# A graph layer on one core: the scaled sum ahead of the candidate's tanh on ScalarE, its count ahead of the candidate's input on VectorE, the low sum ahead of the spread on TensorE

## The chip, the cores and the metric

One Trainium2 chip, one of its cores. The metric is the device time of one execution in microseconds (us). Times come as the median of several runs of the same kernel; one further execution is recorded by the profiler, and all durations below come from that one.

## What is computed

A graph network layer over 50,000 nodes of 256 features and 75,000 edges, wrapped in a residual and a second normalization:

```python
h = jnp.concatenate([x[row], x[col]], axis=-1)
msgs = jax.nn.silu(h @ W1.T + b1) @ W2.T + b2
agg = jax.ops.segment_sum(msgs, row, num_segments=n_nodes)
agg = agg / (cnt + 1e-08)          # cnt: how many messages a node has
gi = agg @ w_ih.T + b_ih
gh = x @ w_hh.T + b_hh
r = jax.nn.sigmoid(i_r + h_r)      # i_*, h_*: thirds of gi and gh
z = jax.nn.sigmoid(i_z + h_z)
n = jnp.tanh(i_n + r * h_n)        # the candidate
x_new = (1.0 - z) * n + z * x
return gamma * (x_new - mu) / jnp.sqrt(var + 1e-05) + beta
...
x = _layernorm(x + layer(x))
```

## The kernel before

The nodes are cut into 391 tiles of 128. A first stage (about 930 us) multiplies all nodes by the halves of `W1` and sorts the edges into a table. The second stage, which the change touches, walks over the 391 tiles and does all the rest. No planner orders it: each engine has a hand-written list of pairs (offset, stage), and in step c it runs for each pair, in the order of the list, that stage for tile c + offset. The first ten steps are written out, then a hardware loop runs six steps per pass (`XS`), and some steps follow. Every engine takes its instructions strictly in the order of its list, and a wait holds all that is behind it on that engine.

The stages that matter here, by tile and line of the second stage:

- POOL, in a step: `gather` (two indirect loads of neighbour rows, L1278, for tile c+2), `message_low` (L1291, tile c: the part of the messages that the rounded copy leaves out), two small ones for the norms (L1306, L1311), `differ` (L1285, tile c-1: x minus the candidate; it waits for the candidate), and in every third step `fetch_slot` (a small copy, L1270).
- TensorE (PE): `transpose_mean` (L989, tile c-1), `hidden_gates` (tile c), `input_gates` (tile c-1), `sum_high` (L976, tile c), `spread_first` (L966, L967, tile c+1), `sum_low` (L981, tile c; it waits for `message_low`), `spread_second` (L966, L967), `hidden_candidate`, `transposes` (L919, L921). The gate products run in a helper, L932.
- VectorE (DVE), at the end of a step: `reset_gate` (L1136, tile c-1), `candidate_input` (L1143, tile c-1), `number` (L1172, tile c: the count of the finished sum plus 1e-8; it waits for `sum_low`), `inverse` (L1176, its reciprocal), `add_destinations` (L1120), `add_beta`, `residual` (L1202, tile c-3).
- ScalarE (ACT), at the end of a step: `gates` (L1048, tile c-1), `candidate` (L1072, tile c-1: the tanh, into `cand`), `scale_sum` (L1079, tile c: the sum times its inverse, into `mean`). At the start of the next step `mean_high` (L1025) waits for `transpose_mean`, which waits for `scale_sum`.

So `mean` of tile c is made in step c, and PE turns it first thing in step c+1.

Of the kernel before, what the change touches and what calls it, by code (L numbers as in the profile page):

```python
# [36 lines left out]
NT = -(-N // P)  # L37
# [30 lines left out]
def build(nc, x, src, dst, W1, b1, W2, b2, w_ih, w_hh, b_ih, b_hh, gamma, beta, out):  # L68
    ctx = ExitStack()
    with ctx:  # L70
# [86 lines left out]
        with ExitStack() as tmp:  # L157
# [19 lines left out]
            with nc.Block() as block:  # L177
# [60 lines left out]
                @block.tensor  # L238
                def _(pe):
                    pe.wait_ge(const_made, 2)  # L240
                    for n, (loaded, _, _, blocks) in enumerate(banks_of):
                        pe.wait_ge(loaded, 16)
                        for b, (raw, o, col) in enumerate(blocks):
                            last = nc.tensor.transpose(banks[n][:, b * P:(b + 1) * P], raw[:, o, col:col + P], ident[:, :])
                        last.then_inc(w_transposed, 1)

                @block.scalar
                def _(act):
                    act.wait_ge(rows_ready, 2)
                    nc.scalar.activation(c_high[:, :], c_row[:, :], ACT.Copy).then_inc(rows_high, 1)  # L250
                    for n, (_, target, col, _) in enumerate(banks_of):
                        act.wait_ge(w_transposed, n + 1)
                        if target is None:
                            nc.scalar.activation(flat(wih_t)[:, col:col + 512], banks[n][:, :], ACT.Copy)
                        else:
                            nc.scalar.activation(flat(target[0])[:, col:col + 512], banks[n][:, :], ACT.Copy).then_inc(w_high, 1)
# [396 lines left out]
        with ExitStack() as tmp:  # L653
# [171 lines left out]
            def run(eng, stages, lo, hi):  # L825
                def step(u, c):
                    for off, stage in stages:
                        if c + off >= 0 and (c >= LO and not isinstance(u, int) or c + off < NT):
                            stage(u, c + off)
                for c in range(lo, LO):  # L830
                    step(0, c)
                with eng.Fori(0, LOOPS) as u:
                    for c in range(LO, LO + XS):
                        step(u, c)
                for c in range(HI, hi):
                    step(0, c)
# [36 lines left out]
            with nc.Block() as block:  # L873
# [36 lines left out]
                def _(pe):  # L910
# [99 lines left out]

                    pe.wait_ge(rows_placed, 96)
                    with pe.If(rounds["PE"] <= FAST):
                        run(pe, ((-1, transpose_mean), (0, hidden_gates), (-1, input_gates), (0, sum_high), (1, spread_first), (0, sum_low), (1, spread_second),
                                 (0, hidden_candidate), (2, transposes)), -2, NT + 1)
                    with pe.Else():
                        in_turn(pe, (transposes, spread_first, spread_second, hidden_gates, sum_high, sum_low, further,
# [3 lines left out]
                def _(act):  # L1020
# [73 lines left out]
                        nc.scalar.activation(m_msg[:, :], m_pre[:, :], ACT.Silu).then_inc(S["m_silu_done"], 1)  # L1094

                    with act.If(rounds["ACT"] <= FAST):
                        run(act, ((-1, mean_high), (1, x_high), (1, copy_sel_t), (0, silu), (-5, second_norm), (2, widen_sel), (0, put_n), (-1, gates), (-1, candidate), (0, scale_sum)), -2, NT + 5)
                    with act.Else():
                        in_turn(act, (widen_sel, put_n, x_high, copy_sel_t, silu, further, scale_sum, mean_high, gates, candidate,
                                      second_norm), further)  # L1100
# [2 lines left out]
                def _(dve):  # L1103
# [145 lines left out]
                    with dve.If(rounds["DVE"] <= FAST):  # L1249
                        run(dve, ((-1, mean_low), (-5, shift_row), (-4, residual_stats), (-4, residual_stats_there),  # L1250
                                  (-2, gated_difference), (-4, residual_moments), (2, select), (-2, new_state), (1, x_low),
                                  (-2, state_stats), (-2, state_stats_there), (-3, norm_gamma), (-2, state_moments),
                                  (-1, reset_gate), (-1, candidate_input), (0, number), (0, inverse),
                                  (1, add_destinations), (-1, add_beta), (-3, residual)), -2, NT + 5)
                    with dve.Else():
                        in_turn(dve, (select, x_low, add_destinations, further, number, inverse, mean_low, reset_gate,
# [124 lines left out]
```

## Time and profile before

| | |
|---|---|
| median of 3 runs | 3450.36 us (3434.79 to 3455.89) |
| profiled execution | 3457.28 us, its span 3455.6 us |
| PE busy | 3354.5 us (97%) |
| PE weight loads busy | 2985.8 us (86%) |
| DVE busy | 3040.9 us (88%) |
| POOL busy | 2579.8 us (75%) |
| ACT busy | 2368.5 us (69%) |
| granted clock of PE, mean | 0.995 of 2.4 GHz |
| DMA, mean | 150 GB/s |

Busy time of matmuls is modelled at their ends, so 97% doesn't say that PE is at its peak. The span has one execution's instructions from first to last; 1.7 us of the profiled execution's time lie around it. The second stage takes from about 930 us to the end.

### The profile page before, as it was taken

To read this page: it belongs to the slowest core of one execution; us is meant where nothing else is said; L and a number is where in the kernel's file an instruction comes from. 1 tells how busy PE (TensorE), PEld (TensorE's weight loads), DVE (VectorE), ACT (ScalarE), POOL (GpSimd) and SP (SyncE) were. 2 spreads that over 40 slices of the span, in tenths; PEclk is the share of its full clock that TensorE was granted. 3 is DMA by queue.
4 is the path that set the end of the run, shared out by engine and by line. 5 is a ranking of instruction groups with operands and counts; after the bars stand their busy time and mean duration, and the time that the engine had idled before them with its cause. 6 is when DMAs were issued, how large, how long until landed. Compare 5 with 4: busy or idle time off the path is not lost.

```text
span 3455.6 us, 90153 instructions
## 1 busy us (share of the span) xinstructions
PE 3354.5 (97%) x22746; PEld 2985.8 (86%) x22747; DVE 3040.9 (88%) x10198; ACT 2368.5 (69%) x5982; POOL 2579.8 (75%) x3189
## 2 busy tenths in 40 slices
PE   6999999999899999999999999999999999999998
PEld 5888888888688888888888888888888888888887
DVE  5888888888589989999999999998999999999998
ACT  4666666666477777777777777777777777777776
POOL 3666666666577778777777877877787777877876
PEclk9999999999899999999999999999999999999999
DMA  5666666666434334443434334443443444443432
GB/s 168 240 237 240 234 237 238 243 233 235 165 119 124 121 118 127 121 125 118 124 121 124 122 120 124 124 124 120 126 124 121 121 125 124 122 124 121 126 120 89
DMA packets 271310, 517.69 MB, mean 150 GB/s; under 512 B 55334, under 2 KB 157766, under 8 KB 258856
## 3 DMA queue, kind: packets, MB, share of 16 engines
q1 hardware_dynamic: 214984, 414.38, 36.4%
q0 software_dynamic: 56288, 102.89, 10.0%
q8 instruction: 14, 0.23, 0.0%
q14 instruction: 24, 0.20, 0.0%
HBM read 311.44 MB, written 205.62 MB: 150 GB/s over the span
## 4 chain that ended last, share of the span: by engine, by line
PE 64%; DVE 4%; issue 2%; ACT 1%; POOL 1%; DMA 0%; SPq 0%; ACTq 0%; DVEq 0%; POOLq 0%
PE bank L932 43%; PE bank L989 5%; PE bank L981 2%; PE bank L967 2%; PE bank L966 2%; PE bank L976 2%; PE bank L995 2%; PE bank L919 2%; DVE sb_sel L1128 2%; PE bank L998 1%; PE bank L921 1%; ACT sb_mh L1025 1%; DVE sb_stats L1160 0%; ACT sb_mean L1079 0%; DVE sb_cand_in L1143 0%
## 5 line engine op out<-in xcount | busy, mean ns | idle before, releaser
L1278 POOL DMA_INDIRECT sb_got<-xb_rows,sb_slot x782 | 789.0, 1009 | 195.2 <-issue 192.2
L630 POOL DMA_INDIRECT edge_table<-sb_pay,sb_index x586 | 574.8, 981 | 196.4 <-issue 187.3
L932 PE MATMUL bank<-sb_whh,sb_xh 128*128 128x512 f32 (+1 forms) x3128 | 711.6, 350 | 0.0
L932 PE MATMUL bank<-sb_wc,sb_mh 128*128 128x512 f32 (+1 forms) x3128 | 682.1, 340 | 0.0
L932 PEld LDWEIGHTS bank<-sb_wc,sb_mh 128*128 128x128 f32 x3128 | 507.4, 188 | 88.8
L1291 POOL TENSOR_TENSOR sb_msg_l<-sb_msg,sb_msg_h 128x512 fp32r<-128x512 f32 x391 | 510.0, 1304 | 25.8 <-ACT sb_msg L1041 12.9
L932 PEld LDWEIGHTS bank<-sb_whh,sb_xh 128*128 128x128 f32 x3128 | 479.4, 189 | 41.3 <-issue 5.1
L1072 ACT ACTIVATE sb_cand<-sb_cand_in 128x256 f32<-128x256 f32 x391 | 163.5, 418 | 379.2 <-DVE sb_cand_in L1143 379.2
L932 PE MATMUL bank<-sb_wc,sb_ml 128*128 128x512 f32 (+1 forms) x1564 | 401.8, 338 | 0.0
L932 PE MATMUL bank<-sb_whh,sb_xl 128*128 128x512 f32 (+1 forms) x1564 | 400.6, 337 | 0.0
L1285 POOL TENSOR_TENSOR sb_diff<-sb_xs,sb_cand 128x256 f32<-128x256 f32 x391 | 286.1, 732 | 125.2 <-ACT sb_cand L1072 125.2
L1025 ACT ACTIVATE sb_mh<-bank 128x384 fp32r<-128x384 f32 x391 | 192.2, 491 | 260.7 <-PE bank L989 260.7
L1311 POOL TENSOR_TENSOR sb_rstd<-sb_arg,sb_columns 128x2 f32<-128x2 f32 (+1 forms) x393 | 284.6, 724 | 30.8
L548 DVE CUSTOM_DVE_ANT_0 sb_scratch<-bank,sb_onehot 128x392 f16<-128x392 f32 x586 | 304.8, 557 | 0.0
L932 PEld LDWEIGHTS bank<-sb_wc,sb_ml 128*128 128x128 f32 x1564 | 266.9, 188 | 36.5
L408 PE MATMUL bank<-sb_w1b,sb_xt_high 128*128 128x256 f32 x1564 | 297.9, 313 | 0.4 <-DVE sb_xt_low L555 0.4
L494 ACT ACTIVATE sb_rows<-bank 128x256 f32<-128x256 f32 x391 | 150.3, 384 | 212.7 <-PE bank L408 212.6
L932 PEld LDWEIGHTS bank<-sb_whh,sb_xl 128*128 128x128 f32 x1564 | 266.6, 188 | 33.5
L1106 DVE TENSOR_TENSOR sb_ml<-bank,sb_mh 128x256 fp32r<-128x256 f32 x391 | 166.2, 425 | 141.1 <-ACT sb_mh L1025 141.1
L1120 DVE TENSOR_TENSOR sb_pre<-bank,sb_got 128x512 f32<-128x512 f32 x391 | 270.4, 692 | 4.7 <-PE bank L967 3.3
L561 DVE TENSOR_TENSOR sb_parts<-bank,sb_parts 128x256 fp32r<-128x256 f32 x391 | 165.9, 424 | 115.1 <-ACT sb_parts L501 106.2
L1038 ACT ACTIVATE sb_msg_h<-sb_pre 128x512 fp32r<-128x512 f32 x391 | 252.5, 646 | 0.0
(148 smaller groups left out, 9432.0 us busy)
## 6 DMA issues: line engine op xcount, KB each, us to landing
sb_part<-xa_rows SPq DMA_DIRECT2D x390, 256.0 KB, 3.1
xa_rows<-sb_parts SPq DMA_DIRECT2D x97, 1024.0 KB
sb_xs<-in_x_dram SPq DMA_DIRECT2D x390, 128.0 KB, 2.0
out_dram<-sb_out_sb SPq DMA_DIRECT2D x390, 128.0 KB, 2.4
sb_x<-in_x_dram SPq DMA_DIRECT2D x97, 512.0 KB
xb_rows<-sb_rows SPq DMA_DIRECT2D x97, 512.0 KB, 2.7
sb_got<-xb_rows,sb_slot POOLq DMA_INDIRECT x782, 3.5
edge_table<-sb_pay,sb_index POOLq DMA_INDIRECT x586
```

Of the source, the lines that this page charges most:

```text
L408: last = nc.tensor.matmul(row_bank[q % 2][:, 0:D], xt[:, q % 2, d, :], w[:, d, :], start=False, stop=(n == 5), skip_group_check=True)
L548: nc.vector.tensor_tensor_reduce(out=scratch[:, half, :], in0=rank_bank[half][:, 0:NW], in1=onehot[:, q, half, :], scale=1.0, scalar=0.0, ...
L630: pool.indirect_dma_start(table, bass.IndirectOffsetOnAxis(ap=index[:, c % 2, n:n + 1], axis=0), pay[:, c % 2, n:n + 1], None, bounds_chec ...
L932: mm = nc.tensor.matmul(bank, left(k), right[:, k, a:z], start=first and n == 0, stop=last and n == 5, skip_group_check=put)
L989: last = nc.tensor.transpose(b_mean[:, k * P:(k + 1) * P], mean[:, c % 2, k * P:(k + 1) * P], ident[:, :])
L1025: nc.scalar.activation(mh[:, c % 2, :], b_mean[:, 0:3 * P], ACT.Copy).then_inc(S["mh_done"], 1)
L1038: nc.scalar.activation(msg_h[:, c % 2, :, 0:D], rows_of_pre, ACT.Silu).then_inc(S["silu_h_done"], 1)
L1120: nc.vector.tensor_tensor(pre[:, c % 2, :], b_pre[:, :], got[:, c % 3, :], ALU.add).then_inc(S["pre_ready"], 1)
L1278: pool.indirect_dma_start(got[:, c % 3, r * D:(r + 1) * D], None, xb_rows, bass.IndirectOffsetOnAxis(ap=slot[:, (c // GROUP) % 2, r, c % G ...
L1285: nc.gpsimd.tensor_tensor(diff[:, c % 2, :], xs[:, c % XS, :], cand[:, c % 2, :], ALU.subtract).then_inc(S["diff_done"], 1)
L1291: nc.gpsimd.tensor_tensor(msg_l[:, c % 2, :, :], msg[:, :, :], msg_h[:, c % 2, :, 0:D].bitcast(F32), ALU.subtract).then_inc(S["msg_l_done" ...
L1311: nc.gpsimd.tensor_tensor(rstd[:, c % 3, k], arg[:, c % 3, k], columns[:, 0:2][:, k], ALU.pow).then_inc(S["rstd_done"], 1)
```

## The change

On ScalarE `scale_sum` runs ahead of `candidate`. On VectorE `number` runs ahead of `candidate_input`; `inverse` stays behind it. On TensorE `sum_low` runs ahead of `spread_first`, so that both spreads stand together behind it. Nothing is added or removed, and no wait is changed. The lists for the other branch (`Else`, for tables with more rounds) are as before.

```diff
                     with pe.If(rounds["PE"] <= FAST):
-                        run(pe, ((-1, transpose_mean), (0, hidden_gates), (-1, input_gates), (0, sum_high), (1, spread_first), (0, sum_low), (1, spread_second),
+                        run(pe, ((-1, transpose_mean), (0, hidden_gates), (-1, input_gates), (0, sum_high), (0, sum_low), (1, spread_first), (1, spread_second),
                                  (0, hidden_candidate), (2, transposes)), -2, NT + 1)
...
                     with act.If(rounds["ACT"] <= FAST):
-                        run(act, ((-1, mean_high), (1, x_high), (1, copy_sel_t), (0, silu), (-5, second_norm), (2, widen_sel), (0, put_n), (-1, gates), (-1, candidate), (0, scale_sum)), -2, NT + 5)
+                        run(act, ((-1, mean_high), (1, x_high), (1, copy_sel_t), (0, silu), (-5, second_norm), (2, widen_sel), (0, put_n), (-1, gates), (0, scale_sum), (-1, candidate)), -2, NT + 5)
...
                                   (-2, state_stats), (-2, state_stats_there), (-3, norm_gamma), (-2, state_moments),
-                                  (-1, reset_gate), (-1, candidate_input), (0, number), (0, inverse),
+                                  (-1, reset_gate), (0, number), (-1, candidate_input), (0, inverse),
                                   (1, add_destinations), (-1, add_beta), (-3, residual)), -2, NT + 5)
```

## Rows read from the trace of the kernel before

**Rows 1.** Chain of waits in one step: start us, us held, what holds it.
```profile
2005.24 0.22 PE bank L919 x2
...
2005.57 0.41 PE bank L989 x3
```

**Rows 2.** PE's waits, 1000 to 3400 us: us in total, times, longest.
```profile
PE bank L989 <- ACT sb_mean L1079: 27.6, 32, 0.9
```

**Rows 3.** The line of scale_sum: ns min/median/max, first and last start.
```profile
L1079 ACT ACTIVATE sb_mean<-bank,sb_inv x391: 457/459/480, 938.6 to 3437.8; 128x258 f32<-128x258 f32 x196
```

**Rows 4.** Timeline of ACT (start us, us taken, line, tiles): tanh and scaled sum.
```profile
2004.60 0.42 ACT L1072 ACTIVATE sb_cand<-sb_cand_in 128x256 f32<-128x256 f32 x1 [0.98 <-DVE sb_cand_in L1143]
2004.92 0.46 ACT L1079 ACTIVATE sb_mean<-bank,sb_inv 128x258 f32<-128x258 f32 x1
...
2011.19 0.46 ACT L1079 ACTIVATE sb_mean<-bank,sb_inv 128x258 f32<-128x258 f32 x1
```

**Rows 5.** Timeline of PE's weight loads in the same step.
```profile
2003.54 0.19 PEld L966 LDWEIGHTS bank<-sb_part,sb_sel_t 128*128 128x128 f32 x1
...
2003.78 0.30 PEld L981 LDWEIGHTS bank<-sb_msg_l,sb_sel 128*128 128x128 f32 x2
...
2005.43 0.31 PEld L989 LDWEIGHTS bank<-sb_ident,sb_mean 128*128 128x128 f32 x3
```

**Rows 6.** Timeline of DVE in the same step.
```profile
2004.14 0.42 DVE L1143 SCALAR_TENSOR_TENSOR sb_cand_in<-sb_u_sb,bank 128x256 f32<-128x256 f32 x1
...
2004.48 0.15 DVE L1172 TENSOR_SCALAR sb_inv<-bank 128x1 f32<-128x1 f32 x1
...
2004.66 0.16 DVE L1176 RECIPROCAL sb_inv<-sb_inv 128x1 f32<-128x1 f32 x1
2004.77 0.69 DVE L1120 TENSOR_TENSOR sb_pre<-bank,sb_got 128x512 f32<-128x512 f32 x1
...
2005.71 0.48 DVE L1202 SCALAR_TENSOR_TENSOR sb_o_sb<-sb_g_sb,sb_rstd,sb_xbeta 128x256 f32<-128x256 f32 x1
```

**Rows 7.** Timeline of POOL: differ and message_low, one pair of each kind of step.
```profile
2005.09 0.73 POOL L1285 TENSOR_TENSOR sb_diff<-sb_xs,sb_cand 128x256 f32<-128x256 f32 x1 [0.35 <-ACT sb_cand L1072]
...
2008.36 1.30 POOL L1291 TENSOR_TENSOR sb_msg_l<-sb_msg,sb_msg_h 128x512 fp32r<-128x512 f32 x1
...
2011.36 0.73 POOL L1285 TENSOR_TENSOR sb_diff<-sb_xs,sb_cand 128x256 f32<-128x256 f32 x1 [0.35 <-ACT sb_cand L1072]
2012.04 0.19 POOL L1270 COPY sb_slot<-sb_slots 128x12 int32 x1
...
2014.70 1.20 POOL L1291 TENSOR_TENSOR sb_msg_l<-sb_msg,sb_msg_h 128x512 fp32r<-128x512 f32 x1
...
2025.12 0.73 POOL L1285 TENSOR_TENSOR sb_diff<-sb_xs,sb_cand 128x256 f32<-128x256 f32 x1 [0.34 <-ACT sb_cand L1072]
...
2028.44 1.49 POOL L1291 TENSOR_TENSOR sb_msg_l<-sb_msg,sb_msg_h 128x512 fp32r<-128x512 f32 x1
...
2031.59 0.73 POOL L1285 TENSOR_TENSOR sb_diff<-sb_xs,sb_cand 128x256 f32<-128x256 f32 x1 [0.22 <-ACT sb_cand L1072]
2032.27 0.46 POOL L1270 COPY sb_slot<-sb_slots 128x12 int32 x1
...
2035.23 1.20 POOL L1291 TENSOR_TENSOR sb_msg_l<-sb_msg,sb_msg_h 128x512 fp32r<-128x512 f32 x1
```

**Rows 8.** Timeline of a step in which message_low was late, four engines.
```profile
1285.73 1.19 POOL L1291 TENSOR_TENSOR sb_msg_l<-sb_msg,sb_msg_h 128x512 fp32r<-128x512 f32 x1
...
1286.98 0.30 PEld L981 LDWEIGHTS bank<-sb_msg_l,sb_sel 128*128 128x128 f32 x2 [1.19 <-POOL sb_msg_l L1291]
...
1287.71 0.17 DVE L1176 RECIPROCAL sb_inv<-sb_inv 128x1 f32<-128x1 f32 x1
...
1287.91 0.48 ACT L1079 ACTIVATE sb_mean<-bank,sb_inv 128x258 f32<-128x258 f32 x1 [0.97 <-DVE sb_inv L1176]
```

**Rows 9.** Timeline of DVE: a select that took long.
```profile
2014.20 1.76 DVE L1128 TENSOR_SCALAR sb_sel<-sb_lane,sb_slot 128x128 f16<-128x128 f16 x2
```

## The prediction

> **What bounds the kernel now.** I read the page's chain of waits first, then PE's waits, then one step of six on the timeline, engine by engine. The first stage is not touched. In the second, the chain runs on PE nearly all the time, so a step costs what PE needs for it plus what PE waits. The 391 scaled sums start between 938.6 and 3437.8 us [rows 3], so the mean step is (3437.8 - 938.6) / 390 = 6.41 us. A plain step, from one scaled sum to the next, is 2011.19 - 2004.92 = 6.27 us [rows 4].
>
> PE waits at one place that the change aims at, the transposes of the mean, L989. In the profile's view of waits it does so 32 times for 27.6 us, up to 0.9 us a time [rows 2]. But it also waits a little in every plain step: the scaled sum ends at 2004.92 + 0.46 = 2005.38 and L989's weights load at 2005.43 [rows 4, 5]. Three transposes there hold the chain for 0.41 us, where two like them at L919 take 0.22, which makes 0.33 for three [rows 1]: some 0.08 us of a plain step is this wait. The 32 long ones come from steps like the one with the select of 1.76 us [rows 9], which makes everything behind it on DVE late.
>
> The reader is to see a second thing, which no wait of PE shows. POOL waits 0.35 us for the tanh before each `differ` [rows 7], then goes on to the gathers and to `message_low` of the next step, on which PE's `sum_low` depends. Today that costs nothing: in the plain step `message_low` ends at 2008.36 + 1.30 = 2009.66 [rows 7], and `sum_low` loads its weights one step after 2003.78, at about 2003.78 + 6.27 = 2010.05 [rows 4, 5], 0.39 us later.
>
> **The change, part by part.** No instruction is added; the cost is in order alone.
>
> TensorE: `sum_low` is ahead of two matmuls that took 2003.78 - 2003.54 = 0.24 us [rows 5]. It can start 0.24 us earlier if `message_low` is there (its margin falls from 0.39 to 0.15). The spread moves back by as much; its reader, `add_destinations`, starts on DVE after `inverse` anyway, at 0.
>
> VectorE: `number` was 0.34 us behind `candidate_input` (2004.14 to 2004.48), `inverse` 0.18 behind `number` [rows 6]. Now `number` comes first, then `candidate_input`, then `inverse`. The distance from `number` to the next instruction is not in the trace; the nearest row is the other one-column operation, `inverse`, with 2004.77 - 2004.66 = 0.11 [rows 6]. So from `number` to `inverse` it is 0.11 + 0.34 = 0.45 us, 0.27 more than now. Queued behind the wait of `number` for `sum_low` are `candidate_input`, and then the tanh, `differ` and all of POOL.
>
> ScalarE: `scale_sum` goes first. In a first step this makes `mean` earlier by about 0.15 us: `number` can start where `candidate_input` did, so `inverse` ends about 0.1 us earlier and the tanh is out of the way. The tanh then starts only after `scale_sum`. From tanh to the next instruction ACT needs 0.32 of 0.42 us [rows 4], so with the same overlap of about 0.1 `scale_sum`, of 0.46, costs 0.36.
>
> Now everything stands in one ring, which closes once per step: tanh, `differ`, gathers, `message_low`, `sum_low`, `number`, `candidate_input`, `inverse`, `scale_sum`, tanh. Before, the tanh did not wait for `number` or `scale_sum` of its step. A ring that closes in one step sets the least length of a step, so its length is the sum that counts.
>
> - `differ` start to `message_low` end. Of six steps (one pass of the loop) three are plain, 2009.66 - 2005.09 = 4.57 [rows 7]. Those with a fetched slot take 2014.70 + 1.20 - 2011.36 = 4.54 and 2035.23 + 1.20 - 2031.59 = 4.84, the one ahead of the loop's turn 2028.44 + 1.49 - 2025.12 = 4.81. The mean is (3 x 4.57 + 4.54 + 4.84 + 4.81) / 6 = 4.65 us.
> - `message_low` end to `scale_sum` start. A step in which `message_low` was late shows it with no slack: 1287.91 - (1285.73 + 1.19) = 0.99 us over PE's `sum_low`, `number` and `inverse` [rows 8]. With `candidate_input` between the last two it is 0.99 + 0.27 = 1.26.
> - `scale_sum` start to tanh start 0.36, tanh 0.42, tanh end to `differ` 2005.09 - 2005.02 = 0.07 [rows 4, 7]: 0.85 us.
>
> Together 4.65 + 1.26 + 0.85 = 6.76 us, more than the 6.27 of a plain step and the 6.41 of the mean one. In the ring POOL comes later against DVE's work, and `message_low` took 1.30 or 1.49 where it began early and 1.20 where it began late [rows 7]; at 1.20 throughout, the mean falls by (3 x 0.10 + 0.29) / 6 = 0.10, to 6.66. I take the middle, 6.71. PE then waits about 0.4 us a step, at L981 for POOL instead of at L989. The selects' long steps go away inside it, since DVE and PE have slack and the late `message_low` no longer meets the select.
>
> The trace shows the ring's pieces but not the ring. Bounds: every gap between engines overlapped and `message_low` short gives about 6.52 (6.66 less 0.07 and two overlaps of some 0.04); the meeting of POOL and DVE below gives 6.98. The loads of x wait for `differ` of five steps before and the gathers are used a step later (5 us); both have room for 0.5 us, so they cost nothing.
>
> The sum: (6.71 - 6.41) x 391 = +117 us. On the profiled execution's 3457 us that makes 3574; the median of the runs lies 7 us lower, so I forecast 3567 for it, +3.4%.
>
> **The meeting of POOL and DVE.** `residual` starts 2005.71 - 2004.66 = 1.05 us after `inverse` [rows 6]. In the new order `differ` starts after `inverse` by 1287.91 - 1287.71 = 0.20 [rows 8], plus 0.85: also 1.05. The small POOL copy behind `differ`, which falls into `residual`'s time, took 0.19 us in one kind of step and 0.46 in the other [rows 7], so I read 0.27 as what POOL loses when it comes second there. `residual` and `differ` both read two tiles of SBUF. If `differ` comes second and is held alike, the ring is 6.71 + 0.27 = 6.98. The Trainium skill, "SBUF — State Buffer", section "Who interferes with whom", says that a VectorE instruction with two SBUF inputs and a GpSimd one that reads SBUF exclude each other for the whole instruction, whichever is first. By it `differ` in second place waits for all of `residual` (0.48 us measured), and the sum would be up to 6.71 + 0.48 = 7.2 us a step; in first place it waits for nothing, and the sum stays. The trace agrees that the second is held, but shows 0.27 for it, not 0.48.
>
> **The rivals.**
> - The ring is longer by that meeting: 6.98 us a step, (6.98 - 6.41) x 391 = +223, about 3673. For it: the two meet within 0.02 us. Against: where they tie, `differ` first costs only DVE, which has slack. Chance 0.13.
> - The ring is hidden or shorter than I count: the late-step price of 0.99 holds waits of its own, or instructions overlap, and the ring is 6.4 to 6.5. Then the time is within 1%, about 3465. Against: the ring would have to be 0.2 us under its rows. Chance 0.10.
> - The other side: the change does what the PE view promises. It decides where the ring is under about 6.19 us. Then the 0.08 us of each step and the 32 waits go: -(0.08 x 391) - 28 = -59, about 3391. For it: L989 is the only long wait of PE [rows 2]. Against: it needs POOL to be 0.5 us faster. Chance 0.05.
> - My forecast, a ring of 6.6 to 6.85 us (3525 to 3622): chance 0.60; between it and its neighbours 0.12, all but a little of it slower.
>
> **How the numbers follow.** About 1% (35 us) is what a measurement here can tell from no change. Faster by more than that is the third rival, 0.05; within it the second, 0.10; slower the rest, 0.85. The range of 3505 to 3650 leaves out the faster rival, most of the one within 1% and half of the longest ring, together about 0.2.
>
> **What would show it.** After, PE's waits must have L981 on `message_low` of POOL in nearly every step, 0.3 to 0.5 us each, and few or none at L989. POOL's `differ` waits for the tanh by 0.8 us or more where it waited 0.35; `number` waits for L981 in every step; a step is 6.6 to 6.85 us; the selects of 1.76 us are gone. `residual` or `differ` at 0.7 us or more shows the meeting and who lost it. The forecast is wrong if the waits at L981 are rare: then the ring doesn't bind, and the step's length is PE's.

## The result, and the profile after

The changed kernel takes 3698.02 us (median of 3, 3692.56 to 3698.64) where the kernel before took 3450.36: 1.0695 times as long, interval 1.0666 to 1.0724. Slower was forecast, by half as much: 3567 us, range 3505 to 3650. The loss of 248 us is twice the +117 of the sum.

Engines and chain of waits. PE is busy 92% of the span for 97% before, and the chain, of which PE had 64% before, has left it. The chain of the kernel before, then the page of the changed one:

```profile
PE 64%; DVE 4%; issue 2%; ACT 1%; POOL 1%; DMA 0%; SPq 0%; ACTq 0%; DVEq 0%; POOLq 0%
...
PE 3411.0 (92%) x22746; PEld 2994.7 (81%) x22747; DVE 2999.2 (81%) x10198; ACT 2363.2 (64%) x5982; POOL 2669.2 (72%) x3189
...
DVE 24%; issue 18%; PE 15%; POOL 15%; ACT 3%; DVEq 1%; POOLq 0%; DMA 0%; SPq 0%; ACTq 0%
POOL sb_msg_l L1291 12%; PE bank L981 4%; PE bank L932 4%; DVE sb_stats L1160 3%; DVE sb_stats L1207 3%; DVE sb_xn L1155 3%; DVE sb_o_sb L1202 3%; ACT sb_mh L1025 3%; DVE sb_sel L1128 2%; PE bank L989 2%; DVE sb_shift L1226 2%; DVE sb_mv L1214 1%; DVE sb_xbeta L1194 1%; POOL sb_rstd L1311 1%; PE bank L966 1%
```

Waits of the changed kernel, 1000 to 3600 us, of PE, DVE and POOL (us in total, times, longest):

```profile
PE bank L981 <- POOL sb_msg_l L1291: 199.8, 370, 1.9
...
DVE sb_inv L1172 <- PE bank L981: 290.4, 370, 2.1
...
POOL sb_diff L1285 <- ACT sb_cand L1072: 398.5, 355, 1.2
```

PE's 32 waits at L989 [rows 2] are gone. In their place it waits at L981 for `message_low` in all 370 steps of that stretch, 199.8 / 370 = 0.54 us each; `number` waits there too, and POOL waits about 1.1 us for the tanh where it waited 0.35 [rows 7]. The line of `scale_sum`, beside [rows 3]:

```profile
L1079 ACT ACTIVATE sb_mean<-bank,sb_inv x391: 476/478/482, 937.4 to 3673.0; 128x258 f32<-128x258 f32 x196
```

The mean step is (3673.0 - 937.4) / 390 = 7.01 us for 6.41. One turn of the ring in the timeline of the changed kernel (answers to [rows 4 to 8]):

```profile
2013.80 1.20 POOL L1291 TENSOR_TENSOR sb_msg_l<-sb_msg,sb_msg_h 128x512 fp32r<-128x512 f32 x1
...
2015.05 0.30 PEld L981 LDWEIGHTS bank<-sb_msg_l,sb_sel 128*128 128x128 f32 x2 [0.83 <-POOL sb_msg_l L1291]
...
2015.59 0.16 DVE L1172 TENSOR_SCALAR sb_inv<-bank 128x1 f32<-128x1 f32 x1 [0.88 <-PE bank L981]
...
2015.67 0.42 DVE L1143 SCALAR_TENSOR_TENSOR sb_cand_in<-sb_u_sb,bank 128x256 f32<-128x256 f32 x1
...
2016.01 0.15 DVE L1176 RECIPROCAL sb_inv<-sb_inv 128x1 f32<-128x1 f32 x1
...
2016.20 0.48 ACT L1079 ACTIVATE sb_mean<-bank,sb_inv 128x258 f32<-128x258 f32 x1 [1.98 <-DVE sb_inv L1176]
...
2016.58 0.41 ACT L1072 ACTIVATE sb_cand<-sb_cand_in 128x256 f32<-128x256 f32 x1
...
2017.01 0.48 DVE L1202 SCALAR_TENSOR_TENSOR sb_o_sb<-sb_g_sb,sb_rstd,sb_xbeta 128x256 f32<-128x256 f32 x1
2017.06 1.03 POOL L1285 TENSOR_TENSOR sb_diff<-sb_xs,sb_cand 128x256 f32<-128x256 f32 x1 [1.11 <-ACT sb_cand L1072]
...
2018.25 1.01 POOL L1278 DMA_INDIRECT sb_got<-xb_rows,sb_slot  x1 [0.16 <-issue]
...
2019.56 1.30 POOL L1278 DMA_INDIRECT sb_got<-xb_rows,sb_slot  x1 [0.30 <-DVE sb_mv L1214]
...
2019.62 0.41 DVE L1155 SCALAR_TENSOR_TENSOR sb_xn<-sb_zd,sb_cand 128x256 f32<-128x256 f32 x1
...
2020.89 1.19 POOL L1291 TENSOR_TENSOR sb_msg_l<-sb_msg,sb_msg_h 128x512 fp32r<-128x512 f32 x1
```

Every piece starts when the piece before it lets it go, and this turn of the ring closes after 2020.89 - 2013.80 = 7.09 us. From the end of `message_low`, 2015.00, to `scale_sum` it is 1.20 us (1.26 was counted), from there to `differ` 0.86 (0.85 counted). Two pieces on POOL are longer than they ever were before: `differ` 1.03 us for 0.73, 0.05 us behind `residual`; and the second gather 1.30 us, with `new_state` (L1155) beginning 0.06 behind it. Not every step has both: between 1500 and 2700 us the second gather is long (1.23 to 1.31 us) in 112 of 169 steps, and the mean of `differ`, 0.93 us where single ones take 0.74 or 1.02, says that it too is long in about two steps of three.

### The profile page after: what moved, and what is told of

The parts are those of the page before. It is cut to its first block, busy times and chain, and to the rows that moved or that the text cites. A ratio compares the mean times of both kernels' runs of the same rounds, so it can differ in the third digit from the quotient of the medians.

```text
span 3690.9 us, 90153 instructions
## 1 busy us (share of the span) xinstructions
PE 3411.0 (92%) x22746; PEld 2994.7 (81%) x22747; DVE 2999.2 (81%) x10198; ACT 2363.2 (64%) x5982; POOL 2669.2 (72%) x3189
## 4 chain that ended last, share of the span: by engine, by line
DVE 24%; issue 18%; PE 15%; POOL 15%; ACT 3%; DVEq 1%; POOLq 0%; DMA 0%; SPq 0%; ACTq 0%
POOL sb_msg_l L1291 12%; PE bank L981 4%; PE bank L932 4%; DVE sb_stats L1160 3%; DVE sb_stats L1207 3%; DVE sb_xn L1155 3%; DVE sb_o_sb L1202 3%; ACT sb_mh L1025 3%; DVE sb_sel L1128 2%; PE bank L989 2%; DVE sb_shift L1226 2%; DVE sb_mv L1214 1%; DVE sb_xbeta L1194 1%; POOL sb_rstd L1311 1%; PE bank L966 1%
## 5 line engine op out<-in xcount | busy, mean ns | idle before, releaser
L1278 POOL DMA_INDIRECT sb_got<-xb_rows,sb_slot x782 | 852.7, 1090 | 192.0 <-issue 105.5
L1285 POOL TENSOR_TENSOR sb_diff<-sb_xs,sb_cand 128x256 f32<-128x256 f32 x391 | 363.4, 929 | 441.0 <-ACT sb_cand L1072 419.4
L1079 ACT ACTIVATE sb_mean<-bank,sb_inv 128x258 f32<-128x258 f32 x391 | 186.9, 478 | 732.7 <-DVE sb_inv L1176 732.7
L1291 POOL TENSOR_TENSOR sb_msg_l<-sb_msg,sb_msg_h 128x512 fp32r<-128x512 f32 x391 | 469.3, 1200 | 20.2 <-ACT sb_msg L1041 11.0
L981 PE MATMUL bank<-sb_msg_l,sb_sel 128*128 128x256 f32 x782 | 197.2, 334 | 210.4 <-POOL sb_msg_l L1291 210.2
L981 PEld LDWEIGHTS bank<-sb_msg_l,sb_sel 128*128 128x128 f32 x782 | 116.3, 188 | 290.6 <-POOL sb_msg_l L1291 290.6
L1172 DVE TENSOR_SCALAR sb_inv<-bank 128x1 f32<-128x1 f32 x391 | 62.1, 159 | 307.5 <-PE bank L981 307.5
```

The source lines that it names most:

```text
L981: last = nc.tensor.matmul(b_sum[:, 0:D], sel[:, c % 3, r, :], msg_l[:, c % 2, r, :], start=False, stop=(r == FAST - 1))
L1079: nc.scalar.activation(mean[:, c % 2, 0:D + 2], b_sum[:, 0:D + 2], ACT.Copy, scale=inv[:, 1, c % 2:c % 2 + 1]).then_inc(S["mean_ready"], 1)
L1278: pool.indirect_dma_start(got[:, c % 3, r * D:(r + 1) * D], None, xb_rows, bass.IndirectOffsetOnAxis(ap=slot[:, (c // GROUP) % 2, r, c % G ...
L1285: nc.gpsimd.tensor_tensor(diff[:, c % 2, :], xs[:, c % XS, :], cand[:, c % 2, :], ALU.subtract).then_inc(S["diff_done"], 1)
L1291: nc.gpsimd.tensor_tensor(msg_l[:, c % 2, :, :], msg[:, :, :], msg_h[:, c % 2, :, 0:D].bitcast(F32), ALU.subtract).then_inc(S["msg_l_done" ...
```

## The experiments

Times stand as ratios to the kernel before on the same chip (its median there was between 3434 and 3472 us). Mean steps are worked out as above, from the first and last start of `scale_sum` in one profile each; the kernel before has 6.41 on the first chip. Where a kernel reads PSUM in place of SBUF, part of its result is left out: x in the row "residual from PSUM", the candidate in "new_state from PSUM", the candidate and the selection of rows in the last two.

| kernel | ratio, 95% interval | mean step, us |
|---|---|---|
| changed kernel | 1.0695 [1.0666, 1.0724] | 7.01 |
| ScalarE's edit alone | 1.0111 [1.0095, 1.0128] | 6.53 |
| VectorE's edit alone | 1.0150 [1.0133, 1.0167] | 6.57 |
| TensorE's edit alone | 1.0007 [0.9996, 1.0019] | 6.46 |
| changed, TensorE's edit undone | 1.0669 [1.0647, 1.0690] | 6.94 |
| changed, residual moved away | 1.0141 [1.0124, 1.0158] | 6.57 |
| changed, residual from PSUM | 1.0191 [1.0174, 1.0208] | 6.57 |
| changed, new_state from PSUM | 1.0511 [1.0486, 1.0536] | 6.82 |
| changed, new_state moved back | 1.1025 [1.1006, 1.1043] | 7.30 |
| ScalarE's edit, residual moved away | 1.0032 [1.0019, 1.0044] | 6.43 |
| before, select moved ahead | 1.0891 [1.0873, 1.0909] | 7.19 |
| changed, gathers ahead | 1.0391 [1.0370, 1.0412] | 6.70 |
| before, gathers ahead | 1.0581 [1.0560, 1.0602] | 6.87 |
| ScalarE's edit, gathers ahead | 1.0799 [1.0773, 1.0825] | 7.05 |
| changed, gathers ahead, select and new_state from PSUM | 0.9879 [0.9856, 0.9902] | 6.25 |
| before, select and new_state from PSUM | 0.9960 [0.9948, 0.9972] | 6.34 |

**Each edit alone.**

```diff
-(-1, gates), (-1, candidate), (0, scale_sum))
+(-1, gates), (0, scale_sum), (-1, candidate))      # ScalarE alone
```

> The kernel before, with the edit on ScalarE alone: scale_sum ahead of candidate. Ring theory: the swap on ScalarE closes the ring (tanh, differ, gathers, message_low, sum_low, number, inverse, scale_sum, tanh) by itself, and it is shorter than in the changed kernel by the 0.23 us that candidate_input puts between number and inverse. From the changed kernel's 7.0 us a step that gives at most 6.77; with fewer meetings of POOL and VectorE 6.5. So 3520 to 3600 us, PE waiting for message_low at L981. Rival (it is the reordering on VectorE that costs, ScalarE's only takes the tanh out of the way of scale_sum): 3390 to 3450, no wait at L981.

Measured 1.0111, 6.53 us a step, 3508 us: under the range of the ring theory, a miss by the number. The waits are the theory's and not the rival's: PE waits at L981, in 114 of 368 steps between 1000 and 3400 us, and not at L989. So the swap on ScalarE closes the ring by itself, but the ring holds PE up in two steps of six only (6.89 and 6.98 us); the other four take 6.25 to 6.36. It costs 1.1%, not 7%. Its timeline shows the meeting that the prediction had feared, with the other winner:

```profile
2035.74 1.04 DVE L1202 SCALAR_TENSOR_TENSOR sb_o_sb<-sb_g_sb,sb_rstd,sb_xbeta 128x256 f32<-128x256 f32 x1
2035.75 0.74 POOL L1285 TENSOR_TENSOR sb_diff<-sb_xs,sb_cand 128x256 f32<-128x256 f32 x1 [0.89 <-ACT sb_cand L1072]
```

`differ` begins 0.01 us behind `residual`, keeps its 0.74 us, and `residual` takes 1.04 for 0.48. VectorE has that time. In the changed kernel `differ` begins 0.05 us behind and loses.

```diff
-(-1, reset_gate), (-1, candidate_input), (0, number), (0, inverse),
+(-1, reset_gate), (0, number), (-1, candidate_input), (0, inverse),      # VectorE alone
```

> The kernel before, with the edit on VectorE alone: number ahead of candidate_input. Ring theory: a ring closes too, over number, candidate_input and the tanh, but without inverse and scale_sum ahead of the tanh: 4.55 to 4.93 us from differ to message_low's end, 0.68 to candidate_input, 0.45 to the tanh, 0.50 to differ: 6.2 to 6.55 us a step, so 3440 to 3515 us. Rival (VectorE's order is the cause of the loss): near 3698.

Measured 1.0150, 3523 us, 6.57 us a step: 8 us past the expectation, and inside it by the ratio (3515 / 3450 = 1.019). The way there is not the one expected: PE waits at L981 only 3 times, and the weight load of its `transpose_mean` waits for `mean` in 304 of 365 steps. So another ring binds, which runs over PE and `scale_sum`: `inverse` is 0.42 us behind `number` for 0.19, and `mean` is later by it. That this ring sets the step is argued from the starts; no run isolates it.

```diff
-(0, sum_high), (1, spread_first), (0, sum_low), (1, spread_second),
+(0, sum_high), (0, sum_low), (1, spread_first), (1, spread_second),      # TensorE alone
```

> The kernel before, with the edit on TensorE alone: sum_low ahead of spread_first. Ring theory: no ring closes, and scale_sum still waits behind the tanh on ScalarE, so nothing moves: 3440 to 3465 us. Rival (message_low, with only 0.15 us of margin left, stalls PE in many steps): over 3480 us with many waits at L981.

1.0007: nothing. In microseconds (3474) it is past the expectation, since the kernel before took 3472 on that chip; by the ratio it holds. The reverse, the changed kernel with this edit undone:

> The changed kernel without its edit on TensorE (sum_low again behind spread_first). Ring theory: in the ring TensorE waits for message_low anyway and does spread_first in that time, so the part is worth nothing: 3695 to 3720 us. Rival (the earlier sum_low is part of what shifts the phases): another time by over 1%.

1.0669 beside 1.0695 by ratio, with intervals that overlap. Its 3663 us are under what was expected, in microseconds and by the ratio (3695 / 3450 = 1.071), and the step is 6.94 us for 7.01. The two profiles differ in what POOL's instructions take: here `differ` is long in nearly every step (mean 1006 ns for 929), the gathers less so (1052 for 1091), and the small copy not at all (189 for 390). So the rival, that this edit shifts the phases, is right in kind, but the time moves by 1% at most; how much of that is the edit and how much the chip stays open. The 7% does not need this edit.

**The meeting of residual and differ.** First moved away, then left in place with one input taken from PSUM:

```diff
-(1, add_destinations), (-1, add_beta), (-3, residual))
+(-3, residual), (1, add_destinations), (-1, add_beta))
```

> The changed kernel, with residual (two SBUF inputs) moved on VectorE from behind add_beta to ahead of add_destinations, so that it no longer runs when differ starts. Theory that POOL loses its meetings with VectorE: differ falls from 1.03 to 0.73 us and the small copy from 0.39 to 0.19, the step by about 0.28 us, so about 3590 us; if gathers then also come ahead of new_state, another 0.2 us a step, 3510. Rival (differ is long for another reason, such as its place behind two norms or ScalarE's writing of cand): no change, 3690 to 3700.

```diff
-scalar=rstd[:, c % 3, 0:1], in1=xbeta[:, c % 3, :],
+scalar=rstd[:, c % 3, 0:1], in1=beta_p,
```

> The changed kernel, with residual at its old place but its second tile read from PSUM (beta alone) instead of SBUF (x plus beta), which leaves x out of the result. Same instruction, size, waits and place. Theory that two SBUF inputs are what meets POOL: differ falls to 0.73 us and the copy to 0.19, as with residual moved away: 3510 to 3540 us. Rival (any VectorE work beside differ slows it, or its late start does): differ stays at 1.03 us, 3700 to 3720 us.

1.0141 and 1.0191 (3519 us both), each 6.57 us a step. The ring still sets the step: PE's weight load at L981 waits for `message_low` in 356 steps of about 358 between 1000 and 3350 us, in both. POOL's groups, 1000 to 3400 us (count, then total and mean ns): the changed kernel,

```profile
L1278 POOL DMA_INDIRECT sb_got<-xb_rows,sb_slot x684 | 746.0, 1091 | 166.8 <-issue 89.7 <-DVE sb_mv L1214 77.1
...
L1285 POOL TENSOR_TENSOR sb_diff<-sb_xs,sb_cand 128x256 f32<-128x256 f32 x342 | 317.7, 929 | 385.0 <-ACT sb_cand L1072 365.9 <-DVE sb_pre L1120 19.1
...
L1270 POOL COPY sb_slot<-sb_slots 128x12 int32 x114 | 44.5, 390 | 0.0
```

and the one in which `residual` reads PSUM:

```profile
L1278 POOL DMA_INDIRECT sb_got<-xb_rows,sb_slot x732 | 723.6, 989 | 179.9 <-issue 179.9
...
L1285 POOL TENSOR_TENSOR sb_diff<-sb_xs,sb_cand 128x256 f32<-128x256 f32 x366 | 269.5, 736 | 393.8 <-ACT sb_cand L1072 360.2 <-DVE sb_pre L1120 33.5
...
L1270 POOL COPY sb_slot<-sb_slots 128x12 int32 x122 | 23.4, 192 | 0.0
```

Its timeline has `differ` 0.06 us behind `residual`, nearly the distance of the changed kernel (0.05), and no loss:

```profile
2008.18 0.48 DVE L1202 SCALAR_TENSOR_TENSOR sb_o_sb<-sb_g_sb,sb_rstd,bank 128x256 f32<-128x256 f32 x1
2008.24 0.74 POOL L1285 TENSOR_TENSOR sb_diff<-sb_xs,sb_cand 128x256 f32<-128x256 f32 x1 [1.09 <-ACT sb_cand L1072]
```

So it is the second tile from SBUF that holds POOL up, not VectorE's work as such. The Trainium skill ("SBUF — State Buffer", section "Who interferes with whom") has such an instruction and a GpSimd one that reads SBUF exclude each other for a whole instruction. The runs agree that one waits, but for less than the whole of the other: 0.3 us for `differ` beside a `residual` of 0.48, and 0.56 for `residual` beside a `differ` of 0.74. Nor is it always the first by its start in the profile that wins: with ScalarE's edit alone `residual` begins 0.01 us ahead, and waits.

The gathers got shorter too, from 1091 to 989 ns, though nothing was done to them. That is a second meeting, and these two runs remove it along with the first: with a shorter `differ`, `new_state` comes 0.14 to 0.47 us behind the second gather's start, and no gather is long. So their gain of 0.44 us a step is that of both.

**The meeting of new_state and the second gather.** First moved:

```diff
-(2, select), (-2, new_state), (1, x_low),
+(2, select), (1, x_low), (-2, new_state),
```

> The changed kernel, with new_state (two SBUF inputs) moved on VectorE from ahead of x_low to behind it, 0.33 us later. Theory that the second gather is long (1.3 us for 0.96) where new_state begins before the gather reads its list: the second gather falls to 0.96 us, the step by about 0.2 us or 80 us in all, to about 3640 us; differ stays at 1.03 us. Rival (the gather is long because of select or because its traffic is slow): no change, 3700 to 3720.

1.1025: the gather did fall to 0.96 us, and the kernel lost another 3%. Its timeline, POOL and VectorE:

```profile
2014.51 0.96 POOL L1278 DMA_INDIRECT sb_got<-xb_rows,sb_slot  x1 [0.30 <-DVE sb_mv L1214]
...
2014.88 2.11 DVE L1155 SCALAR_TENSOR_TENSOR sb_xn<-sb_zd,sb_cand 128x256 f32<-128x256 f32 x1
...
2015.49 1.21 POOL L1291 TENSOR_TENSOR sb_msg_l<-sb_msg,sb_msg_h 128x512 fp32r<-128x512 f32 x1
```

`new_state` now comes 0.37 us behind the gather's start. It takes 2.11 us and ends only after the gather and after the whole of `message_low`, which began 0.61 us behind it. Of the 391 instances of `new_state` 192 are so held, 190 of them for over 1.8 us. The mechanism was right, the time wrong: the run moved the meeting instead of taking it away. So the meeting was isolated by what is read:

```diff
-scalar=0.5, in1=cand[:, c % 2, :],
+scalar=0.5, in1=gamma_p,
```

> The changed kernel, with new_state at its place, but reading gamma from PSUM in place of the candidate from SBUF, which leaves the candidate out of the sum. Theory: the second gather falls from 1.17 us in the mean to 0.96, differ stays at 1.03 where it meets residual, the step is 6.8 us, 0.2 less: 1.035 to 1.045 times the kernel before. Rival (the gather is slowed by select, or the gain is lost as when new_state was moved): 1.065 or more.

1.0511, 6.82 us a step. The step is the one expected, 6.8; the ratio is over the 1.035 to 1.045, in part because the kernel before took 3443 us on that chip. POOL's groups:

```profile
L1278 POOL DMA_INDIRECT sb_got<-xb_rows,sb_slot x704 | 698.3, 992 | 170.7 <-issue 108.0 <-DVE sb_mv L1214 62.5
...
L1285 POOL TENSOR_TENSOR sb_diff<-sb_xs,sb_cand 128x256 f32<-128x256 f32 x353 | 327.4, 927 | 396.2 <-ACT sb_cand L1072 372.4 <-DVE sb_pre L1120 23.8
```

The gathers lose their 0.1 us each, 2 x (1.091 - 0.992) = 0.20 us a step, and `differ` stays long: the two meetings stand apart. They add up: 6.57 us without either; with `differ` 0.19 longer and a third of the copy's 0.20, 0.06, it is 6.82; with the gathers' 0.20 it is 7.02, and 7.01 was measured. The same sum for the kernel with TensorE's edit undone, which it was not made for, gives 6.57 + 0.27 + 2 x 0.063 = 6.97, for 6.94.

The distance alone does not decide the second meeting. In another step of the changed kernel `new_state` comes as close, and nothing is lost:

```profile
2033.77 0.96 POOL L1278 DMA_INDIRECT sb_got<-xb_rows,sb_slot  x1 [0.30 <-DVE sb_mv L1214]
2033.82 0.41 DVE L1155 SCALAR_TENSOR_TENSOR sb_xn<-sb_zd,sb_cand 128x256 f32<-128x256 f32 x1
```

At 0.04 to 0.06 us behind, the gather takes 1.28 to 1.31 us in some steps and 0.96 to 0.98 in others; what decides there is not shown.

**ScalarE's edit without the meeting.** 

> The kernel before, with the edit on ScalarE and residual moved ahead of add_destinations; VectorE's number and TensorE's sum_low stay. Ring theory: differ to message_low's end 4.48 us without meetings, 1.03 to scale_sum, 0.37 to the tanh, 0.50 to differ: 6.38 us a step against 6.40 to 6.45 before, so 3440 to 3475 us, no longer select of 1.7 us. Rival (POOL's late start costs by itself): over 3500 us.

1.0032, 3464 us, 6.43 us a step: the ring of 6.38 is no gain and hardly a loss, and PE waits at L981 only 63 times between 1000 and 3350 us. Of the kernels here that have ScalarE's edit and a complete output this is the fastest, and it doesn't beat the kernel before.

**The long selects of the kernel before.**

```diff
-(-2, gated_difference), (-4, residual_moments), (2, select), (-2, new_state),
+(2, select), (-2, gated_difference), (-4, residual_moments), (-2, new_state),
```

> The kernel before, with select moved on VectorE ahead of gated_difference, about 0.5 us earlier, so that it ends before the second gather and message_low. Theory that its 32 long instances come from message_low starting while it still waits for the gather: they vanish, and 32 times 1.2 us with them: 3425 to 3450 us beside 3472. Rival (they come from elsewhere, or move to another instruction): no change.

1.0891. The selects are no longer held (0.49 us at most), but `new_state` is, in 318 of 391 steps:

```profile
2001.65 1.62 DVE L1155 SCALAR_TENSOR_TENSOR sb_xn<-sb_zd,sb_cand 128x256 f32<-128x256 f32 x1
...
2001.79 1.20 POOL L1291 TENSOR_TENSOR sb_msg_l<-sb_msg,sb_msg_h 128x512 fp32r<-128x512 f32 x1
```

It begins 0.14 us ahead of `message_low`, while the gather still runs, and `message_low` gets in first. In the plain step of the kernel before it began 0.17 us ahead of the `message_low` of 2008.36 [rows 7], and won:

```profile
2008.19 0.42 DVE L1155 SCALAR_TENSOR_TENSOR sb_xn<-sb_zd,sb_cand 128x256 f32<-128x256 f32 x1
```

Why it wins there and loses here no run isolates. The median `new_state` takes 1370 ns for 421, and PE waits for `mean` at L989 again, 275 times for 257 us between 1000 and 3400 us. So the kernel before stands on a narrow ledge: its order has this meeting in about 32 steps, another has it in most.

**The gathers out of the ring.**

```diff
-run(pool, ((2, gather), (0, message_low), (3, slot_there), (-2, arguments), (-4, last_arguments),
+run(pool, ((3, slot_there), (0, message_low), (3, gather), (-2, arguments), (-4, last_arguments),
```

> The changed kernel, with POOL's list turned: the gathers of a step moved from the head of the next step, behind differ, to right behind message_low, one tile further ahead. Same work on POOL, same buffers. Ring theory: the two gathers (2.3 us and the meetings in them) leave the ring, which falls under 5 us and binds no more; a step is then as long as TensorE or POOL needs, 6.2 to 6.5 us, so 3380 to 3480 us. Rival (the tanh behind scale_sum, or VectorE's order, costs by itself): 3600 us or more.

> The kernel before, with the same turn of POOL's list alone. No ring over POOL binds there, so the theory has no gain in the plain step; what changes is which instructions of VectorE and POOL meet. If message_low no longer meets select and new_state, the 32 long selects vanish: 3420 to 3440 us beside about 3455; if a meeting gets worse, slower.

> The kernel before, with the edit on ScalarE and the turn of POOL's list. Ring theory: scale_sum ahead of the tanh then has its gain, 0.08 us of wait at L989 a step and the tanh's 0.33 us out of the way of scale_sum, and no ring over POOL: 3380 to 3440 us. Rival as above: 3500 us or more.

1.0391, 1.0581 and 1.0799 (3568, 3633 and 3707 us). No gain that the theory had came: the first lies between the theory's range and the rival's, the second is slower, which was left open for a meeting that gets worse, and the third lies in the rival's range, over 3500 us. In the changed kernel PE's wait at L981 is gone, as the ring theory has it, and half of the steps are short (6.06 to 6.21 us, for 7.2 to 7.3 in the others); but PE waits at L989 again, 116 us in 175 steps. The timeline of the first shows what fills the others:

```profile
2005.72 1.50 POOL L1291 TENSOR_TENSOR sb_msg_l<-sb_msg,sb_msg_h 128x512 fp32r<-128x512 f32 x1 [1.39 <-ACT sb_msg L1041]
2005.73 0.42 DVE L1155 SCALAR_TENSOR_TENSOR sb_xn<-sb_zd,sb_cand 128x256 f32<-128x256 f32 x1
...
2011.92 1.33 DVE L1128 TENSOR_SCALAR sb_sel<-sb_lane,sb_slot 128x128 f16<-128x128 f16 x2
2011.98 1.22 POOL L1291 TENSOR_TENSOR sb_msg_l<-sb_msg,sb_msg_h 128x512 fp32r<-128x512 f32 x1 [0.60 <-issue]
```

Where `new_state` ties with `message_low` it wins and POOL pays 0.3 us, off the path. Where the two selects of a step come at that time they take 1.33 us for 0.39, and the loss of 0.94 is on the path. The mean `select` takes 469, 449 and 554 ns in the three kernels for 234 in the changed one, most in the slowest. That fits held selects as the cause, but these three runs do not exclude the rival. The last pair of runs takes both instructions' second tile out of SBUF (gamma from PSUM for the lane numbers of `select` and for the candidate):

> The changed kernel, with the gathers ahead of differ, and select and new_state each reading gamma from PSUM in place of a tile of SBUF, which leaves out the selection of rows and the candidate. Neither ring nor meetings are left but differ's with residual and gated_difference. Theory: all steps are like the 6.07 us ones of the kernel with the gathers ahead: 0.95 to 0.98 times the kernel before. Rival (the order costs by itself): 1.02 or more.

> The kernel before, with select and new_state each reading gamma from PSUM, which leaves out the same. Theory: the 32 long selects go, all steps are plain ones of 6.27 us with 0.02 for the loop's turn: 0.98 times the kernel before. If select from PSUM is slower by more than VectorE's slack, up to 1.00.

0.9879 and 0.9960. The changed kernel without ring and meetings is at 6.25 us a step, faster than the kernel before by 1.2% and than its own counterpart by 0.8%. The rival, 1.02 or more, is out: without ring and meetings the order costs nothing. The gain is less than was expected (0.95 to 0.98, and 0.98); `select` from PSUM takes 330 ns in the mean for 234 in the changed kernel, which may be why. The difference of the pair, 6.34 - 6.25 = about 0.08 us a step, has the size that [rows 1] gave for the wait at L989, and fits a gain of the order as such. It is not isolated: the pair also differs in POOL's turned list, and the kernel before with that turn was not run without the meetings. What speaks for the order is that the kernel before with the turn alone still has most of its short steps at 6.27 us, as without the turn. No kernel with complete output that has this gain was found.

## Why the prediction was wrong

- What bounds the kernel before, and the ring. Right: waits at L981 in every step (0.54 us each, for 0.3 to 0.5), none at L989, and POOL waiting 1.1 us for the tanh. What the prediction did not say: no edit alone costs over 1.5%, and the 7% needs the edits on ScalarE and VectorE together, without TensorE's.
- `message_low` end to `scale_sum`, 1.26 us, and on to `differ`, 0.85: measured 1.20 and 0.86. `number` to `candidate_input` is 0.08 us, not 0.11, and from the start of `sum_low` to `number` it is 0.54 us in both kernels.
- **The step that failed** is "differ start to message_low end", 4.65 us, lowered to 4.55 and then taken at the middle. It priced POOL's stretch by the kernel before. `message_low` at 1.20 throughout came true. But in the changed kernel `differ` takes 0.93 in the mean for 0.73, and the second gather 1.23 to 1.31 in two steps of three for 0.96: the two meetings, 0.25 and 0.20 us a step. From one `message_low`'s start to the next the ring is 7.01 us in the mean, 0.30 over the 6.71 of the sum; 0.30 x 391 = 117 us is nearly all of the miss of 131.
- The meeting of `residual` and `differ` was named, with 6.98 us a step and 3673 us, and given 0.13. The tie was seen to 0.02 us, but the text let `differ` win it, with no row for that. In the changed kernel `residual` starts 1.00 us after `inverse` (2016.01 to 2017.01) for 1.05 before, in part since `add_destinations` follows `inverse` 0.08 us behind, for 0.11; `differ`, 1.05 us after `inverse` as counted, then came 0.05 us late. With ScalarE's edit alone it came 0.01 us late, and won. The price of a lost tie was near: 0.27 by the rows, 0.30 measured; the 7.2 us a step that took all 0.48 was too long.
- The second gather's meeting with `new_state` (0.20 us a step) was not foreseen. That 6.98 and 7.01 are so near is in part luck: the ring without meetings is 6.57, not 6.71, and two meetings of 0.25 and 0.20 come on top.
- The range. It cut the longest ring in half, though `differ` and `residual` tied within what the rows can resolve. A range that held that rival whole would have reached to 3673, and still not to 3698: the second meeting stood in none of its terms.

## What to carry to other kernels

Before an instruction is put ahead of another on one engine, follow what the one behind it releases, through all engines, until it comes back to itself: if that ring closes in one step, its sum is the floor of a step, and no engine's busy share shows it. Then lay the ring's pieces beside the other engine that shares their access to memory: durations of the old profile hold only as long as the phases do. When an instruction moves by 0.3 us, list what it now meets, and take a tie as a loss where the loser is on the ring.

## What the runs showed of the hardware

- A VectorE instruction that reads two tiles of SBUF and a POOL instruction that reads SBUF hold each other up. The order is decided within hundredths of a microsecond: POOL's `differ` won when it began 0.01 us behind `residual` (`residual` 1.04 us for 0.48) and lost at 0.05 (`differ` 1.03 for 0.73).
- An indirect load is held as well: the second gather took 1.30 us for 0.96 in a step where `new_state` began 0.06 us behind it, and 0.96 where `new_state` came 0.37 us behind or read PSUM. At 0.04 to 0.06 us behind, both lengths occur.
- A VectorE instruction that waits for a gather can then lose to the next POOL instruction too, though it began 0.61 us earlier: 2.11 us for 0.42.
